# One more order for the norm-forms, the swapped pairs, the next pair's statistics, and the maxima by halves

## The chip, the cores and the metric

The program runs on one core of a Trainium2 chip. Its time is the device time of one execution in microseconds (us), from runs without a profile; one further execution was taken with the hardware profiler, and the rows below come from that one. A core has five engines that run side by side, each in its own order: TensorE (PE, with its weight loads PEld), VectorE (DVE), ScalarE (ACT), GpSimd (POOL) and SyncE (SP), which here only issues transfers (DMAs). They wait for each other by semaphores. An engine that waits lets nothing pass that stands behind.

## The reference

Four blocks follow each other on x, 16 batches of 512 tokens with 256 features; each adds its result to x and begins with a layer norm:

```python
x = x + _L0_attn_a_ref(_layernorm(x, axis=-1), ...)
x = x + _L0_ffn_ref(_layernorm(x, axis=-1), ...)
x = x + _L0_attn_b_ref(_layernorm(x, axis=-1), ...)
x = x + _L0_ffn_ref(_layernorm(x, axis=-1), ...)
...
# attn_a: 16 heads of 16; a second norm inside, rotary pairs, causal
xn = (x - mu) * jax.lax.rsqrt(var + LN_EPS) * ln_gamma + ln_beta
q, k, v = heads(xn @ Wq + bq), heads(xn @ Wk + bk), heads(xn @ Wv + bv)
q, k = apply_rope(q), apply_rope(k)   # x1*cos - x2*sin, x1*sin + x2*cos on neighbours
probs = softmax(masked(q @ k.T / sqrt(16)))
return x + (probs @ v) @ Wo + bo
...
# attn_b: no mask, a bias by distance added to the scores
scores = q @ k.T * scale + pos_bias[:, idx]
return (softmax(scores) @ v) @ Wo.T + bo
...
# ffn: inputs and weights rounded in blocks of 16 to the eight steps of _GRID
gate = fp4_linear(x, w_gate)
y = fp4_linear(x, w_up)
return fp4_linear(silu(gate) * y, w_down)
```

## The kernel before

Each block is a stage of the program with its own buffers, whose names begin with a_, f_, b_ and f_ again; x goes through memory between the stages. The first attention is rotary, the second has a table of biases; one function, `attention`, writes both.

**Attention.** The work of a batch is 32 ticks: 16 heads are handled as 8 pairs of heads, each against 4 tiles of 128 queries. On each engine `body(b)` writes the ticks of batch b, and between them pieces of the neighbouring batches: normalising and projecting batch b+1 and b+2, turning and projecting the output of b-1. At a tick PE makes the score product (`score`, L994) of the two heads f = 0, 1 of the pair into one score tile s_ps with two halves. DVE takes the maximum of each row (`score_max`, L712 in the first attention in one instruction for both halves, L718 in the second, one instruction per half, which adds the table first). The score tile has one buffer, so PE's next product waits until DVE has done both maxima, and DVE's maxima wait until both products are done. Eight ticks later the maxima, turned by PE (`turn_max`, L922) and split in two parts (L726, high and low), are part of the rows of q_stack; a second product (L1026) then gives scores with the keys on the partitions and the maximum already taken away, and ACT takes the exponential (L868). PE weighs the values with it (L1043).

Layer norm in the attentions: DVE makes mean and variance (mv), GpSimd the reciprocal root (rstd, one column per tile, two norms in the first attention), and DVE applies them: `norm_apply` (L677) writes y in the first attention and z in the second; `norm_again` (L686) writes z from y in the first.

Rotary pairs: q and k come as four items i = 0 to 3 (q and k of two halves of the heads). ACT copies an item to plain, SP exchanges neighbouring partitions with two DMAs (`swap_pairs`, L411) into swapped, DVE multiplies by the sine (`rope_sine`, L692), GpSimd splits the result into parts; SP saves the parts to a scratch in memory (`save_item`, L420) and loads them back as the stacks (`load_stack`, L430). In SP's code for batch b, `swap_pairs(b + 1, 3)` stands behind `load_stack(b + 1, 0, 0, ...)`, which waits until the saved parts have landed.

**Feed-forward.** 64 tiles of 128 rows, in pairs. Slot t handles tile t; the even slot (c = 0) and the odd slot (c = 1) of pair i make one pass of a loop of 29 passes (`Fori(1, pairs - 2)`), with two slots ahead of it and some behind. Per tile DVE multiplies gate and up (f_h, L1300, in two parts), rounds h in blocks (h_q L1307, maxima, scale and reciprocal L1312 to L1318, h_norm L1320, h_sum L1325), GpSimd scales it back (L1229), PE turns it and makes the down product (L1458), and DVE adds the residual (f_x_out, L1333, `add_down`), two slots later. The input of pair i+2 is prepared during pair i. In the odd slot: statistics (`z_norm_stats`, L1249 and L1254), GpSimd's root (`z_rstd`, L1222 and L1224), then DVE's f_z with its maxima, scale and reciprocal (`z_apply`, L1261 to L1272) and z divided by its scale (`z_divide`, L1277). In the next even slot: z_sum, z_q and z_dq (L1283 to L1293).

SP's slot is short. In each slot it waits until DVE has done the f_x_out of the same slot (`added`), then issues the load of the residual tile (L1198); in the even slot it next issues the load of the input of pair i+2 (`load_pair`, L1185, as soon as f_z of pair i+1 has been made, since x_in has one buffer), and last the store of the finished tile.

## Time and profile before

| | |
|---|---|
| time, median of 3 runs | 3536.21 us (3530.05 to 3541.29) |
| the profiled execution | 3542.2 us, its span 3540.5 us |
| mean granted TensorE clock | 0.945 |
| PE busy | 3214.2 us (91%) |
| PEld busy | 1902.1 us (54%) |
| DVE busy | 2659.4 us (75%) |
| ACT busy | 2004.6 us (57%) |
| POOL busy | 1057.5 us (30%) |

The span goes from the first instruction to the last. The shares are means over four stages with different limits, so they say little alone: the page's 40 slices show DVE near full only in the two feed-forwards and ACT near full only in the second attention. A granted clock of 1.0 is 2.4 GHz, 0.5 is 1.2 GHz. A busy PE includes instructions that are held up in its pipeline, so it is not PE at its peak.

### The profile page before, as it was taken

Reading aid. Unit: us, or ns where it says so; the run is one execution under the profiler, and the core shown is the slowest. Engines: PE = TensorE matmul, PEld = TensorE weight load, DVE = VectorE, ACT = ScalarE, POOL = GpSimd, SP = SyncE. Lnnn points to the kernel's source line nnn. Section 1 sums busy time; section 2 is a strip of 40 time slices with the busy share of each in tenths; the row PEclk is TensorE's granted clock in tenths of the full one; section 3 lists DMA queues with packets and bytes.
Section 4 is the critical chain, followed back from the end, with each engine's and each line's share of the span. In section 5 each row is a group of like instructions: output and inputs, shape, how many; then the busy total and the mean of one; then the engine's idle time right before and its main releaser. Section 6 shows DMA issues by size and latency. Waiting matters only on the chain. (4 is left out here: it accounts for less than half of the span.)

```text
span 3540.5 us, 63713 instructions
## 1 busy us (share of the span) xinstructions
PE 3214.2 (91%) x18086; PEld 1902.1 (54%) x18086; DVE 2659.4 (75%) x5842; ACT 2004.6 (57%) x3049; POOL 1057.5 (30%) x1253
## 2 busy tenths in 40 slices
PE   5989999999997899999779999999999986999999
PEld 3555555555554577777433444444444433777776
DVE  2566666666755899999367888888888864999997
ACT  1445555555544233333158999999999983333333
POOL 4455555655532122222211121112111100222222
PEclk8799999999997999999769999999999987999999
DMA  5455555555541111111353444444444410111111
GB/s 145 127 142 143 145 155 144 159 143 154 152 124 34 39 44 44 46 49 44 117 155 104 123 132 114 111 131 123 113 116 132 119 40 30 48 47 47 44 44 42
DMA packets 257681, 351.20 MB, mean 99 GB/s; under 512 B 25808, under 2 KB 148560, under 8 KB 257616
## 3 DMA queue, kind: packets, MB, share of 16 engines
q1 hardware_dynamic: 257616, 350.40, 35.1%
q8 instruction: 33, 0.54, 0.1%
q14 instruction: 32, 0.26, 0.0%
HBM read 180.43 MB, written 150.99 MB: 94 GB/s over the span
## 5 line engine op out<-in xcount | busy, mean ns | idle before, releaser
L718 DVE CUSTOM_DVE_ANT_0 b_s_ps<-b_s_ps,b_table 128x512 f32<-128x512 f32 x1024 | 690.0, 715 | 212.1 <-PE b_s_ps L994 191.6
L712 DVE TENSOR_REDUCE a_top<-a_s_ps 128x2 f32<-128x256 f32 (+3 forms) x512 | 421.8, 824 | 260.7 <-PE a_s_ps L1005 260.1
L868 ACT ACTIVATE a_probs<-a_st_ps 128x1024 f32<-128x1024 f32 (+3 forms) x512 | 356.5, 699 | 345.5 <-PE a_st_ps L1026 344.5
L857 ACT ACTIVATE b_st_ps<-b_table 128x1024 f32<-128x1024 f32 x512 | 523.9, 1023 | 10.5
L868 ACT ACTIVATE b_probs<-b_st_ps 128x1024 f32<-128x1024 f32 x512 | 516.5, 1009 | 17.6 <-PE b_st_ps L1026 15.8
L1458 PE MATMUL f_down<-wd_t,f_h_t 128*128 128x256 f32 x1536 | 362.6, 386 | 34.5 <-DVE f_x_out L1333 32.8
L1229 POOL TENSOR_TENSOR f_h_dq<-f_h_q,f_h_scale 128x704 f32<-128x704 f32 x128 | 177.5, 1387 | 674.2 <-DVE f_h_q L1307 674.2
L1389 ACT ACTIVATE f_h_bowl<-f_h_norm 128x704 bf16<-128x704 f32 x128 | 101.1, 790 | 464.3 <-DVE f_h_norm L1320 464.3
L1435 PE MATMUL f_gate<-wgu_t,f_z_t 128*128 128x352 f32 x1024 | 348.2, 463 | 5.2 <-ACT f_z_t L1378 3.0
L1439 PE MATMUL f_up<-wgu_t,f_z_t 128*128 128x352 f32 x1024 | 345.9, 460 | 0.0
L1458 PEld LDWEIGHTS f_down<-wd_t,f_h_t 128*128 128x128 f32 x1536 | 288.6, 191 | 97.6 <-DVE f_x_out L1333 49.7
L994 PE MATMUL b_s_ps<-b_k_stack,b_q_stack 48*128 48x512 f32 x1024 | 251.0, 486 | 72.2 <-DVE b_top L718 64.0
L1043 PE MATMUL b_o_ps<-b_probs,b_values 128*32 128x512 f32 x2048 | 284.1, 628 | 0.3 <-ACT b_probs L868 0.3
L594 POOL TENSOR_SCALAR_AFFINE_SELECT a_probs<-a_probs 128x512 f32<-128x512 f32 x256 | 176.2, 689 | 337.5 <-ACT a_probs L868 337.5
L1026 PE MATMUL b_st_ps<-b_q_stack,b_k_stack 50*128 50x512 f32 x1024 | 261.3, 508 | 8.6 <-ACT b_st_ps L857 8.5
L1439 PEld LDWEIGHTS f_up<-wgu_t,f_z_t 128*128 128x128 f32 x1024 | 195.4, 191 | 109.3 <-issue 1.5
L1435 PEld LDWEIGHTS f_gate<-wgu_t,f_z_t 128*128 128x128 f32 x1024 | 185.5, 191 | 69.7 <-DVE f_h L1300 5.1
L1043 PE MATMUL a_o_ps<-a_probs,a_values 128*32 128x512 f32 (+3 forms) x2048 | 206.2, 477 | 17.6 <-POOL a_probs L594 17.6
L1026 PE MATMUL a_st_ps<-a_q_stack,a_k_stack 50*128 50x512 f32 (+3 forms) x1024 | 220.6, 429 | 0.0
L994 PE MATMUL a_s_ps<-a_k_stack,a_q_stack 48*128 48x128 f32 (+3 forms) x1024 | 193.9, 375 | 26.1 <-DVE a_top L712 23.2
L994 PEld LDWEIGHTS b_s_ps<-b_k_stack,b_q_stack 48*128 48x128 f32 x1024 | 99.4, 190 | 192.2 <-DVE b_top L718 182.3
L1026 PEld LDWEIGHTS b_st_ps<-b_q_stack,b_k_stack 50*128 50x128 f32 x1024 | 98.0, 188 | 185.6 <-issue 104.2
(178 smaller groups left out, 5470.0 us busy)
## 6 DMA issues: line engine op xcount, KB each, us to landing
qk_rows<-a_parts SPq DMA_DIRECT2D x192, 256.0 KB
qk_rows<-b_parts SPq DMA_DIRECT2D x192, 256.0 KB
a_q_stack<-qk_rows SPq DMA_DIRECT2D x128, 192.0 KB, 3.5
a_k_stack<-qk_rows SPq DMA_DIRECT2D x128, 192.0 KB, 4.4
b_q_stack<-qk_rows SPq DMA_DIRECT2D x128, 192.0 KB, 4.0
b_k_stack<-qk_rows SPq DMA_DIRECT2D x128, 192.0 KB, 4.7
a_swapped<-a_plain SPq DMA_DIRECT2D x128, 128.0 KB, 3.3
a_x_in<-in_x SPq DMA_DIRECT2D x16, 512.0 KB, 5.4
```

The lines of the kernel that those rows point to most:

```text
L594: pool.affine_select(out=block, in_=block, compare_op=ALU.is_ge, fill=0.0, base=0, pattern=[[0, G], [1, P]], channel_multiplier=-1).then_i ...
L712: dve.tensor_reduce(out=top[:, g, :].rearrange("p (f c) -> p f c", f=2)[:, :, col], in_=s_ps[:, :, 0:keys_of(qt)], op=ALU.max, axis=AX.X)\
L718: ins = dve.tensor_tensor_reduce(out=s_ps[:, f, :], in0=s_ps[:, f, :], in1=table[:, HT * t + 2 * hp + f, P * qt:P * qt + L], scale=1.0, sc ...
L857: act.activation(st_ps[s % 2][:, :, :], table[:, head:head + 2, P * kt:P * kt + L], ACT.Copy)\
L868: act.activation(probs[:, ko % 2, 2 * pr:2 * pr + 2, first:L], st_ps[s % 2][:, :, first:L], ACT.Exp, scale=SCALE if rotary else 1.0).then_ ...
L994: ins = pe.matmul(s_ps[:, f, 0:keys], q_stack[t][rows, hp, qt * P:(qt + 1) * P], k_stack[t][rows, hp, 0:keys], start=True, stop=True, skip ...
L1026: ins = pe.matmul(st_ps[s % 2][:, f, first:L], k_stack[t][rows, hp, kt * P:(kt + 1) * P], q_stack[t][rows, hp, first:L], start=rotary, sto ...
L1043: ins = pe.matmul(o_ps[VW * j:VW * (j + 1), first:L], values[:, kt, HT * t + G * g + j, :], probs[:, ko % 2, j, first:L], start=(ko == 0), ...
L1229: pool.tensor_tensor(blocks(h_dq[:, c, 0:F]), blocks(h_q[:, :]), spread(h_scale[:, c, :]), ALU.mult)\
L1435: ins = pe.matmul(gate_ps[a][:, 0:HALF], z_t[:, c, j, :], wgu_t[:, j, a * HALF:(a + 1) * HALF], start=(j == 0), stop=(j == DT - 1))
L1439: ins = pe.matmul(up_ps[a][:, 0:HALF], z_t[:, c, j, :], wgu_t[:, j, F + a * HALF:F + (a + 1) * HALF], start=(j == 0), stop=(j == DT - 1))
L1458: ins = pe.matmul(down_ps[:, 0:D], h_t[:, k, :], wd_t[:, k, :], start=(k == 0), stop=(k == FT - 1))
```

## The change

There are four parts.

1. SP, first attention: the exchange of item 3 of batch b+1 is issued ahead of the load of the first stacks of batch b+1.
2. DVE, both attentions: y (or z) of `norm_apply` and z of `norm_again` are made by forms that take rstd as a broadcast second tensor; before, it was a scalar operand per partition.
3. PE and DVE, second attention: the product of half f waits for the maximum of half f of the tick before alone, and the maximum of half f for the product of half f. Two semaphores are added, and the new waits stand inside the loops over f.
4. DVE and GpSimd, feed-forward: the statistics of pair i+2 move from the odd slot to the end of the even slot, the root on GpSimd from the odd to the even slot, and f_z inside the odd slot ahead of h_sum. `z_divide` stays at the end of the odd slot. SP's code is the same.

```diff
@@ sync, attention
                     save_item(b + 1, 1)
...
-                    load_stack(b + 1, 0, 0, at(b, TICKS, 8))
                     if rotary:
                         swap_pairs(b + 1, 3)
+                    load_stack(b + 1, 0, 0, at(b, TICKS, 8))
@@ norm_apply
-                dve.tensor_scalar((y if rotary else z)[:, t, :], x_in[:, t, :], mv[:, t, 0:1], rstd[:, 0, t:t + 1],
-                                  ALU.subtract, ALU.mult).then_inc(normed, 1)
+                dve.scalar_tensor_tensor(out=(y if rotary else z)[:, t, :], in0=x_in[:, t, :], scalar=mv[:, t, 0:1],
+                                         in1=rstd[:, 0, t:t + 1].to_broadcast([P, D]), op0=ALU.subtract,
+                                         op1=ALU.mult).then_inc(normed, 1)
@@ norm_again
-                dve.tensor_scalar(z[:, t, :], y[:, t, :], rstd[:, 1, t:t + 1], None, ALU.mult).then_inc(normed, 1)
+                dve.tensor_tensor(z[:, t, :], y[:, t, :], rstd[:, 1, t:t + 1].to_broadcast([P, D]), ALU.mult)\
+                    .then_inc(normed, 1)
@@ score_max
-                dve.wait_ge(s_done, n + 1)
                 if rotary:
+                    dve.wait_ge(s_done, n + 1)
...
                 else:
-                    dve.sem_inc(gate, 1)
                     for f in range(2):
+                        dve.wait_ge((half_scored, s_done)[f], n + 1)
+                        dve.sem_inc(gate, 1)
...
-                    ins.then_inc(max_done, 1)
+                        ins.then_inc((half_done, max_done)[f], 1)
@@ score
-                since(pe, max_done, n)
+                if rotary:
+                    since(pe, max_done, n)
                 for f in range(2):
+                    if not rotary:
+                        since(pe, (half_done, max_done)[f], n)
...
-                if not rotary:
-                    ins.then_inc(s_done, 1)
+                    if not rotary:
+                        ins.then_inc((half_scored, s_done)[f], 1)
@@ gpsimd, feed-forward slot
-                if c == 1 and has(t, 1, 2 * (pairs - 3) + 1):
+                if c == 0 and has(t, 0, 2 * (pairs - 3)):
                     z_rstd(i + 2)
@@ vector, feed-forward slot
                 if c == 1 and has(t, 1, 2 * (pairs - 3) + 1):
-                    z_norm_stats(i + 2)
+                    z_apply(i + 2)
                 if has(t, 0, NTOK - 1):
                     h_add(t)
                 if has(t, 2, NTOK + 1):
                     add_down(t - 2, c, i - 1)
+                if c == 0 and has(t, 0, 2 * (pairs - 3)):
+                    z_norm_stats(i + 2)
                 if c == 1 and has(t, 1, 2 * (pairs - 3) + 1):
-                    z_apply(i + 2)
                     z_divide(i + 2)
```

DVE in the loop of the feed-forward, kernel before, from the end of the even slot into the odd slot (each row is a line of the code, the operation, and out<-in; REGISTER_ALU and ISA rows are the engine's own bookkeeping of waits):

```order
L1325 SCALAR_TENSOR_TENSOR f_h_sum<-f_h_bowl,f_h_norm 128x704
L1330 ISA
L1333 TENSOR_TENSOR f_x_out<-f_down,f_x_res 128x256
L1298 ISA
L1300 TENSOR_TENSOR f_h<-f_gated,f_up 128x352
L1307 SCALAR_TENSOR_TENSOR f_h_q<-f_h_bowl,f_h_sum 128x704
```

The same place in the changed kernel, where the lines are numbered seven higher:

```order
L1332 SCALAR_TENSOR_TENSOR f_h_sum<-f_h_bowl,f_h_norm 128x704
L1337 ISA
L1340 TENSOR_TENSOR f_x_out<-f_down,f_x_res 128x256
L1254 ISA
L1256 BN_STATS f_stats<-f_x_in 128x6 x2
L1258 REGISTER_ALU
L1261 BN_AGGR f_mv<-f_stats 128x2 x2
L1305 ISA
L1307 TENSOR_TENSOR f_h<-f_gated,f_up 128x352
L1314 SCALAR_TENSOR_TENSOR f_h_q<-f_h_bowl,f_h_sum 128x704
```

The statistics and their means now stand directly behind the even slot's f_x_out, ahead of all of the odd slot.

DVE at the end of the odd slot, kernel before:

```order
L1320 SCALAR_TENSOR_TENSOR f_h_norm<-f_h,f_h_inv 128x704
L1247 ISA
L1249 BN_STATS f_stats<-f_x_in 128x6 x2
L1251 REGISTER_ALU
L1254 BN_AGGR f_mv<-f_stats 128x2 x2
L1324 REGISTER_ALU
L1325 SCALAR_TENSOR_TENSOR f_h_sum<-f_h_bowl,f_h_norm 128x704
L1333 TENSOR_TENSOR f_x_out<-f_down,f_x_res 128x256
L1261 TENSOR_SCALAR f_z<-f_x_in,f_mv,f_rstd 128x256 x2
L1265 TENSOR_REDUCE f_z_amax<-f_z 128x32
```

And in the changed kernel:

```order
L1327 SCALAR_TENSOR_TENSOR f_h_norm<-f_h,f_h_inv 128x704
L1268 TENSOR_SCALAR f_z<-f_x_in,f_mv,f_rstd 128x256 x2
L1272 TENSOR_REDUCE f_z_amax<-f_z 128x32
L1276 ISA
L1277 TENSOR_SCALAR f_z_scale<-f_z_amax 128x32
L1278 REGISTER_ALU
L1279 RECIPROCAL f_z_inv<-f_z_scale 128x32
L1331 REGISTER_ALU
L1332 SCALAR_TENSOR_TENSOR f_h_sum<-f_h_bowl,f_h_norm 128x704
L1340 TENSOR_TENSOR f_x_out<-f_down,f_x_res 128x256
```

Here f_z, its maxima and its reciprocals stand ahead of h_sum and f_x_out, where the statistics stood.

SP in the first attention, kernel before, in the part of a batch in which item 3 is exchanged (qk_rows is the scratch in memory):

```order
L411 DMA a_swapped<-a_plain 64x512 x2
L420 DMA qk_rows<-a_parts 8x16x512 x3
L430 DMA a_q_stack<-qk_rows 48x2x512 x2
L430 DMA a_k_stack<-qk_rows 48x2x512 x2
L411 DMA a_swapped<-a_plain 64x512 x2
L420 DMA qk_rows<-a_parts 8x16x512 x6
```

And in the changed kernel, with the lines one higher:

```order
L412 DMA a_swapped<-a_plain 64x512 x2
L421 DMA qk_rows<-a_parts 8x16x512 x3
L412 DMA a_swapped<-a_plain 64x512 x2
L431 DMA a_q_stack<-qk_rows 48x2x512 x2
L431 DMA a_k_stack<-qk_rows 48x2x512 x2
L421 DMA qk_rows<-a_parts 8x16x512 x6
```

The last exchange stands ahead of the two stack loads.

## Rows read from the trace of the kernel before

**Rows 1.** Windows: length; busy PE, PEld, DVE, ACT, POOL; clock, DMA share, GB/s.

```profile
300.00:1000.00 700.00, 654.54 (x5351) 411.14 (x5347) 468.15 (x795) 372.06 (x663) 387.60 (x485) 0.98 0.54 150
1200.00:1650.00 450.00, 437.54 (x1890) 320.11 (x1889) 417.22 (x816) 153.06 (x315) 110.80 (x106) 1.00 0.15 46
2000.00:2800.00 800.00, 757.01 (x4076) 327.96 (x4075) 664.52 (x1920) 765.99 (x915) 144.76 (x182) 1.00 0.43 119
```

**Rows 2.** Timeline of DVE, 1399 to 1424: start, duration, instruction, [wait ahead].

```profile
1399.35 0.42 DVE L1333 TENSOR_TENSOR f_x_out<-f_down,f_x_res 128x256 f32<-128x256 f32 x1
...
1406.67 0.73 DVE L1261 TENSOR_SCALAR f_z<-f_x_in,f_mv,f_rstd 128x256 f32<-128x256 f32 x2 [0.53 <-POOL f_rstd L1224]
...
1416.50 0.42 DVE L1333 TENSOR_TENSOR f_x_out<-f_down,f_x_res 128x256 f32<-128x256 f32 x1
1416.84 0.51 DVE L1300 TENSOR_TENSOR f_h<-f_gated,f_up 128x352 f32<-128x352 f32 x1
...
1421.02 0.74 DVE L1249 BATCH_NORM_STATS2 f_stats<-f_x_in 128x6 f32<-128x256 f32 x2
```

**Rows 3.** Timeline of PE in the same stretch.

```profile
1416.97 2.86 PE L1458 MATMUL f_down<-wd_t,f_h_t 128*128 128x256 f32 x12 [0.48 <-DVE f_x_out L1333]
```

**Rows 4.** Timeline of SP's queue in the same stretch.

```profile
1417.15 0.33 SPq L1198 DMA_DIRECT2D f_x_res<-x_after_a  x1
1417.81 0.38 SPq L1185 DMA_DIRECT2D f_x_in<-x_after_a  x1
```

**Rows 5.** The input load's line: count, shortest, middle, longest ns, first to last; landing.

```profile
L1185 SPq FUSED_REGOPS  x58: 37/37/42, 1194.8 to 3490.0; - x58
...
DMA to landing us min/median/max: 2.5/3.0/3.3
```

**Rows 6.** Waits of the whole span: us in total, times, longest.

```profile
DVE a_rope_s L692 <- DMA a_swapped<-a_plain: 81.1, 32, 13.6
...
PE a_misc L956 <- DVE a_next_values L699: 25.1, 14, 3.7
```

**Rows 7.** Timeline of SP's queue, 630 to 645.

```profile
640.81 0.78 SPq L430 DMA_DIRECT2D a_k_stack<-qk_rows  x2
641.86 1.17 SPq L411 DMA_DIRECT2D a_swapped<-a_plain  x2
```

**Rows 8.** DMA issues, part 6 of the page.

```profile
a_swapped<-a_plain SPq DMA_DIRECT2D x128, 128.0 KB, 3.3
```

**Rows 9.** Timeline of DVE, 633 to 648.

```profile
634.97 0.69 DVE L692 TENSOR_TENSOR a_rope_s<-a_swapped,a_sin 128x512 f32<-128x512 f32 x1 [1.20 <-DMA a_swapped<-a_plain]
...
645.47 0.69 DVE L692 TENSOR_TENSOR a_rope_s<-a_swapped,a_sin 128x512 f32<-128x512 f32 x1 [1.71 <-DMA a_swapped<-a_plain]
```

**Rows 10.** Timeline of PE, 644 to 648.

```profile
646.55 0.66 PE L956 MATMUL a_misc<-ident,a_heads_out 128*128 128x128 f32 x4 [0.96 <-DVE a_next_values L699]
```

**Rows 11.** Windows, first and last of eight; columns as in rows 1.

```profile
194.00:201.00 7.00, 6.06 (x28) 4.16 (x32) 4.89 (x8) 2.23 (x4) 3.53 (x4) 0.52 0.42 119
...
1023.00:1038.00 15.00, 12.67 (x65) 7.88 (x65) 5.78 (x9) 4.36 (x7) 4.24 (x5) 0.54 0.51 149
```

**Rows 12.** Lines 677 and 726: count, ns shortest, middle, longest, first to last.

```profile
L677 DVE TENSOR_SCALAR a_y<-a_x_in,a_mv,a_rstd x64: 396/1238/1501, 14.3 to 964.7; 128x256 f32<-128x256 f32 x64
L677 DVE TENSOR_SCALAR b_z<-b_x_in,b_mv,b_rstd x64: 394/409/525, 1734.4 to 2770.4; 128x256 f32<-128x256 f32 x64
L726 DVE TENSOR_TENSOR a_m_parts<-a_m_turn,a_m_parts x64: 268/426/1101, 80.4 to 1107.0; 16x128 fp32r<-16x128 f32 x64
L726 DVE TENSOR_TENSOR b_m_parts<-b_m_turn,b_m_parts x64: 273/275/280, 1797.5 to 2914.9; 16x128 fp32r<-16x128 f32 x64
```

**Rows 13.** Waits of 2000 to 2800.

```profile
ACT b_m_turn L845 <- PE b_misc L922: 15.0, 23, 0.8
```

**Rows 14.** A group of part 5 of the page.

```profile
L994 PE MATMUL b_s_ps<-b_k_stack,b_q_stack 48*128 48x512 f32 x1024 | 251.0, 486 | 72.2 <-DVE b_top L718 64.0
```

**Rows 15.** Timeline of DVE, 1799 to 1806.

```profile
1801.41 0.70 DVE L718 CUSTOM_DVE_ANT_0 b_s_ps<-b_s_ps,b_table 128x512 f32<-128x512 f32 x1 [1.05 <-PE b_s_ps L994]
```

More of the change, by code:

```diff
@@ L311, in attention @@
         s_done, max_done = sem("s_done"), sem("max_done")
+        half_scored, half_done = (None if rotary else sem(n) for n in ("half_scored", "half_done"))
         m_turned, m_copied, m_high, m_low = sem("m_turned"), sem("m_copied"), sem("m_high"), sem("m_low")
```

## The prediction

> **What bounds the kernel now.** I read the slices of busy time first, then one stretch of each stage, then the order of single instructions in that stretch, and the waits last. In the first attention TensorE is busy 654.5 of 700 us, ScalarE 372.1, VectorE 468.2. In the feed-forward TensorE is busy 437.5 of 450 us and VectorE 417.2. In the second attention ScalarE is busy 766.0 of 800 us, TensorE 757.0, VectorE 664.5 [rows 1]. So three stages have three different limits, and each edit is priced in its own stage.
>
> The feed-forward needs a closer look, since two engines stand near full there. A pair of row tiles repeats every 17.15 us: the same addition of the residual (f_x_out) starts at 1399.35 and at 1416.50 [rows 2]. VectorE runs through this pair almost without a gap; its one wait of size is 0.53 us ahead of f_z, for GpSimd's reciprocal root [rows 2]. TensorE waits 0.48 us a pair, ahead of the down product, for f_x_out [rows 3], so its work is 17.15 - 0.48 = 16.67 us. VectorE's chain sets the pair; TensorE is 0.48 us behind it.
>
> The input of the next pair matters as much. SyncE's queue works in order: in the even slot it waits for that slot's f_x_out, which starts at 1416.50 and takes 0.42, issues the residual load at 1417.15 and then the load of x_in at 1417.81 [rows 4]. This load takes 2.5 to 3.3 us to land, 3.0 in the middle, and 58 of the 64 loads are issued inside the loops (29 in each feed-forward) [rows 5]. The statistics that read it start at 1421.02 [rows 2], 3.21 us after the issue. So today the load is used almost as soon as it is there, and what hides it are the seven VectorE instructions between f_x_out and the statistics (f_h twice, h_q, h_amax, h_scale, h_inv, h_norm).
>
> **The feed-forward, part by part.** GpSimd's root is taken one slot earlier, and f_z moves ahead of h_sum in the odd slot. What goes is the 0.53 us wait. What is moved besides keeps its length: statistics, f_z, maximum and reciprocals are the same instructions. ScalarE's square of h, which h_sum needs, was covered by the statistics and is now covered by f_z and its followers.
>
> What comes is a wait. The statistics of pair i+2 now stand directly behind the even slot's f_x_out, but their load is still issued by SyncE only after that same f_x_out. Without the wait VectorE would go on at 1416.84, where f_h starts today [rows 2]. With a landing at 1417.81 + 3.2 = 1421.0 it stands for 1421.0 - 1416.84 = 4.2 us. Behind the waiting statistics are queued all of the odd slot: both halves of f_h, h_q, and so GpSimd's rescaling, TensorE's gate product of the next slot and everything after. Nothing on VectorE can pass. The pair becomes 17.15 - 0.53 + 4.2 = 20.8 us; TensorE's 16.67 us fit into it, so VectorE stays the limit and TensorE waits about 4.1 us a pair. Per pair the loss is 4.2 - 0.53 = 3.65, times 58 = **+212 us**. The ends: landing in 2.5 us gives (3.5 - 0.53) x 58 = +170; landing in 3.3 us plus a wake-up of 0.2 us (my estimate, from the 3.21 above against the middle 3.0), with the root's wait not won, gives 4.5 x 58 = +261. I take 4.2, because the load stands in the same place of the queue as today and the stage moves little data beside it.
>
> **First attention: the exchange of pairs ahead of the stack load.** VectorE waits for swapped pairs 32 times, 81.1 us in all; TensorE then waits 14 times, 25.1 us, for the value addition queued behind that wait on VectorE [rows 6]. One case: SyncE issues the key stack at 640.81 (it waits until the saved parts have landed) and only then the exchange at 641.86 [rows 7]; VectorE stands 1.71 us and starts rope_s at 645.47 [rows 9]; TensorE's turn of the heads stands 0.96 us [rows 10]. In the new order the exchange waits only for what it reads: the item copied by ScalarE and the sine product before it, rope_s at 634.97 with 0.69 us [rows 9]. It can then be issued near 636, over 7 us ahead of its use at 643.8, where the bare wait began, and the middle landing of 3.3 us [rows 8] is hidden. The stack load is pushed back by about 1.2 us of issue [rows 7], for a use four ticks later; I cost that at nothing, and if it came late TensorE's score would wait for it.
>
> The wait costs more than itself. After eight of these waits the granted clock falls: eight stretches, 60 us in all, the first 194 to 201 us and the last 1023 to 1038, run at 0.52 to 0.59, mostly the lower level of 1.2 GHz [rows 11]. With 7 us x 0.48, twice 11 x 0.47, four of 4 us x 0.42 and 15 x 0.46, about 27 us of work at the higher level was lost. Both together are 25 + 27 = 52 us, the upper end; the lower end is 0, if the next late thing (the selection on GpSimd) takes the gap. I take **-45**, near the upper end, because VectorE is late there by more than TensorE waits.
>
> **The norm-forms.** The y form takes 396 ns at best, 1238 in the middle, 1501 at most [rows 12], in a stage where GpSimd is busy 387.6 of 700 us [rows 1]; the z form of the second attention, the same operation, takes 409 in the middle [rows 12]. So y is held up by GpSimd. The new forms read two tensors. A row for such a form under the same conditions is the small subtraction of the maxima: 426 ns in the first attention, up to 1101, against 275 in the second [rows 12]. It is held up as well, so I price the edit at **0**. The bounds: if the new y were free of it, 64 x (1.08 - 0.42) = 42 us of VectorE time would go, of which TensorE sees at most some 9; if nothing changed but the second operand, 64 x 0.03 = 2 us would come.
>
> The Trainium skill, SBUF — State Buffer, Who interferes with whom, states that a VectorE instruction with two SBUF inputs still contends with a GpSimd instruction that reads SBUF. That speaks against this edit, and the 426 against 275 ns agree with it; by the rule the term is 0, and without it up to -9.
>
> **Second attention: the halves.** Per tick the score products wait for both maxima and both maxima for both products. ScalarE, the limit there, waits 15.0 us of 800 for the turned maxima, the largest of its waits [rows 13], and is idle 34 in all [rows 1]. So over some 970 us of full ticks no more than 41 us can be won. In the filling, where nothing else runs, VectorE stands 1.05 us a tick [rows 15]; one half's work can hide about 0.7 of it, 16 times, 11 us. The upper end is -52. On the other side the two products run side by side today: 1024 of 486 ns fit into 251.0 us [rows 14]. One after another they would cost 498 - 251 = +247 at most. But the second is held only where TensorE would have waited anyhow, so I take **-15**, about a quarter of what can be won.
>
> **Sum.** 212 - 45 - 0 - 15 = +152. The profiled execution took 3542.2 us (span 3540.5, the rest around it), 6 above the median of 3536.2. 3542 + 152 = 3694, or **3688 us** against the median.
>
> **Rivals.** (1) The other side: the statistics find their input landed. Then VectorE's pair is 16.62 and TensorE's 16.67 decides, a gain of 0.48 x 58 = 28; with -60 from the attentions the time is 3448. It turns on one thing, that the x_in load is issued at least 3.2 us ahead of the even f_x_out's end. For it: the buffer is free earlier. Against it: each of the loads in [rows 4] stands behind the wait for that f_x_out. 4%. (2) The clock: TensorE now has gaps of 1 to 3 us in each pair, and gaps of this size were followed by the lower level in the first attention [rows 6, 11]. TensorE's spare 4.1 us take up the first such stretch of 4 us (2 lost) but not one of 11 (5 lost): 1 to 2.5 us a pair, +58 to +145, 3746 to 3833. Against it: a slower TensorE closes its own gaps. 15%. (3) The halves run one after another in every tick: +186 (a tick 0.36 us longer, 512 times) instead of -15, 3889; against it, above. 2%. (4) The load lands faster with little beside it, and both attentions gain fully: 170 - 52 - 52 = +66, 3602. 6%. (5) The change does nothing measurable, the gains in the attentions paying for the feed-forward: 3536. 1%.
>
> **How the numbers follow.** My forecast has 72%: 3630 to 3770, its ends from +170 to +261 in the feed-forward against -97 to -20 in the attentions, the corners cut. About half of rival 2 lies inside as well, so the range holds 8 in 10. About 0.3% (11 us) is what a measurement of this kernel tells from no change. Faster is rival 1, 4%; same is rival 5, 1%; the rest, 95%, is slower.
>
> **What would show it.** In the changed profile: VectorE's f_stats waits for the DMA of f_x_in some 58 times, about 4 us each, some 240 us in all; the pair is 20.8 us; f_z's wait for the root is gone; VectorE is busy some 80% in that stage instead of 93. The clock there stays at 1.00 or, by rival 2, falls in it. Rope_s waits 16 times fewer, and the turn of the heads no longer waits for the values. y stays near 1.1 us. The first score product of the second attention starts before the second maximum ends. I am wrong in the main if f_stats does not wait.

## The result and the profile after

The changed kernel takes 3649.57 us (median of 4 runs, 3647.15 to 3654.32) against 3533.13 us (4 runs, 3528.66 to 3541.29). The ratio is 1.0329, with a 95% interval of 1.0305 to 1.0352, so it is slower by 116 us. The forecast was 3688 us within 3630 to 3770. The direction, the cause and the range held; the size was 152 and came out at 116.

The profiled execution has a span of 3648.8 us, 108 more than before. Where it went can be read from one row per feed-forward, the register step ahead of each input load inside the loop. It is run 29 times, so first to last are 28 pairs. These are the rows of the kernel before, then of the changed one, from the view of the load's line (count, shortest, middle and longest ns, first to last start):

```profile
L1185 SPq MOVE f_x_in<-x_after_a x29: 29/29/29, 1194.8 to 1675.0; - x29
L1185 SPq MOVE f_x_in<-x_after_b x29: 29/29/29, 3009.8 to 3490.1; - x29
```

```profile
L1192 SPq MOVE f_x_in<-x_after_a x29: 29/29/29, 1143.6 to 1715.3; - x29
L1192 SPq MOVE f_x_in<-x_after_b x29: 29/29/29, 3021.9 to 3594.3; - x29
```

A pair took (1675.0 - 1194.8) / 28 = 17.15 us and now takes (1715.3 - 1143.6) / 28 = 20.42 us, in the second feed-forward 20.44. The same four numbers split the rest: the first loop begins 51 us earlier, so the first attention is shorter by that much. Each loop is longer by 92 us. From the end of the first loop to the begin of the second, which is the second attention with the ends of the feed-forwards, it was 1334.8 us and is 1306.6, so 28 less. After the last row there are 50 us before and 54 now. -51 + 92 - 28 + 92 + 4 = +109, the 108 of the span. The row stands ahead of the stall of its own pass, so the stall of each loop's last pass is not in the 92: one lies in the 28, which would be 31 without it, and the other makes most of the 4.

The three stretches of [rows 1] in the changed kernel (same columns; since the stages have shifted, a window holds another part of its stage):

```profile
300.00:1000.00 700.00, 670.74 (x5558) 423.06 (x5556) 476.18 (x814) 383.58 (x682) 401.64 (x491) 1.00 0.56 155
1200.00:1650.00 450.00, 390.14 (x1587) 278.24 (x1586) 348.55 (x683) 130.41 (x264) 80.72 (x88) 0.95 0.13 38
2000.00:2800.00 800.00, 762.15 (x4165) 353.57 (x4163) 684.99 (x1969) 779.18 (x934) 148.85 (x188) 1.00 0.44 123
```

In the feed-forward VectorE is busy 348.6 of 450 us (77%) instead of 417.2 (93%), TensorE 390.1 instead of 437.5, and the clock is 0.95 instead of 1.00. In both attentions the limiting engine is busier: TensorE 670.7 of 700 instead of 654.5, ScalarE 779.2 of 800 instead of 766.0.

The timeline of VectorE around the moved statistics (start, duration, instruction, wait ahead) answers to [rows 2]:

```profile
1408.06 0.42 DVE L1340 TENSOR_TENSOR f_x_out<-f_down,f_x_res 128x256 f32<-128x256 f32 x1
1412.36 0.75 DVE L1256 BATCH_NORM_STATS2 f_stats<-f_x_in 128x6 f32<-128x256 f32 x2 [3.88 <-DMA f_x_in<-x_after_a]
1413.26 0.25 DVE L1261 BATCH_NORM_AGGREGATE f_mv<-f_stats 128x2 f32<-128x6 f32 x2 [0.15 <-DVE f_stats L1256]
1413.47 0.52 DVE L1307 TENSOR_TENSOR f_h<-f_gated,f_up 128x352 f32<-128x352 f32 x1
...
1417.68 0.73 DVE L1268 TENSOR_SCALAR f_z<-f_x_in,f_mv,f_rstd 128x256 f32<-128x256 f32 x2
```

SyncE's queue in the same place answers to [rows 4], and TensorE's next product to [rows 3]:

```profile
1408.71 0.33 SPq L1205 DMA_DIRECT2D f_x_res<-x_after_a  x1
1409.37 0.38 SPq L1192 DMA_DIRECT2D f_x_in<-x_after_a  x1
1410.02 0.36 SPq L1213 DMA_DIRECT2D x_after_ffn<-f_x_out  x1
```

```profile
1414.05 1.60 PE L1443 MATMUL f_gate<-wgu_t,f_z_t 128*128 128x352 f32 x4 [2.01 <-DVE f_h L1307]
```

f_x_out starts at 1408.06, the load of x_in is issued at 1409.37, and the statistics start at 1412.36, 2.99 us after the issue, having waited 3.88 us. The first half of f_h waits behind them until 1413.47, and TensorE's gate product, which needs that f_h, stands 2.01 us. The wait of 0.53 us ahead of f_z is gone. The waits of the whole span (us in total, times, longest) show how often:

```profile
DVE f_stats L1256 <- DMA f_x_in<-x_after_b: 121.4, 30, 6.8
DVE f_stats L1256 <- DMA f_x_in<-x_after_a: 121.0, 30, 7.2
...
DVE a_rope_s L695 <- DMA a_swapped<-a_plain: 41.5, 21, 13.6
```

Of the 242.4 us for f_stats, 14 belong to the first load of each feed-forward, which the kernel before had too; the 58 others are 3.9 us each. rope_s waits 41.5 us in 21 places, where it was 81.1 in 32 [rows 6].

The line that writes y and z in the changed kernel answers to [rows 12]:

```profile
L678 DVE SCALAR_TENSOR_TENSOR a_y<-a_x_in,a_mv,a_rstd x64: 465/550/1501, 14.3 to 920.0; 128x256 f32<-128x256 f32 x64
L678 DVE SCALAR_TENSOR_TENSOR b_z<-b_x_in,b_mv,b_rstd x64: 466/479/821, 1776.7 to 2788.5; 128x256 f32<-128x256 f32 x64
```

y takes 550 ns in the middle where it took 1238; the forecast had it near 1.1 us. The forecast also had a pair of 20.8 us and 16 waits of rope_s fewer, where the profile has 20.4 us and 11.

### The profile page after: what moved, and what is told of

Same layout as the page of the kernel before. It is cut to its first block and busy times, and to the rows that moved or that the text cites. A ratio compares the mean times of both kernels' runs of the same rounds, so it can differ in the third digit from the quotient of the medians.

```text
span 3648.8 us, 64225 instructions
## 1 busy us (share of the span) xinstructions
PE 3262.1 (89%) x18086; PEld 1952.6 (54%) x18086; DVE 2655.8 (73%) x5842; ACT 2006.3 (55%) x3049; POOL 1036.8 (28%) x1253
## 5 line engine op out<-in xcount | busy, mean ns | idle before, releaser
L1443 PE MATMUL f_gate<-wgu_t,f_z_t 128*128 128x352 f32 x1024 | 385.9, 503 | 128.7 <-DVE f_h L1307 127.4
L1447 PE MATMUL f_up<-wgu_t,f_z_t 128*128 128x352 f32 x1024 | 387.7, 506 | 0.0
L1001 PE MATMUL b_s_ps<-b_k_stack,b_q_stack 48*128 48x512 f32 x1024 | 288.2, 443 | 18.3 <-DVE b_top L722 14.7
L1447 PEld LDWEIGHTS f_up<-wgu_t,f_z_t 128*128 128x128 f32 x1024 | 218.6, 213 | 132.0 <-issue 40.8
L1256 DVE BATCH_NORM_STATS2 f_stats<-f_x_in 128x6 f32<-128x256 f32 x128 | 48.1, 418 | 242.4 <-DMA f_x_in<-x_after_b 121.4
```

What stands on the lines that cost most here:

```text
L1001: ins = pe.matmul(s_ps[:, f, 0:keys], q_stack[t][rows, hp, qt * P:(qt + 1) * P], k_stack[t][rows, hp, 0:keys], start=True, stop=True, skip ...
L1443: ins = pe.matmul(gate_ps[a][:, 0:HALF], z_t[:, c, j, :], wgu_t[:, j, a * HALF:(a + 1) * HALF], start=(j == 0), stop=(j == DT - 1))
L1447: ins = pe.matmul(up_ps[a][:, 0:HALF], z_t[:, c, j, :], wgu_t[:, j, F + a * HALF:F + (a + 1) * HALF], start=(j == 0), stop=(j == DT - 1))
```

## Each part alone

The theory was the sum of the forecast: the feed-forward loses, the exchange and the halves win, the norm-forms are worth nothing. The rival was that the parts act on each other, or that the norm-forms, whose y fell so far, pay for the first attention. Each part was put into the kernel before by itself. The kernel before was measured again beside each group of runs, and every run is compared with the median of its own group.

**The feed-forward alone** (the three edits of DVE and GpSimd of the change, nothing else):

```diff
-                if c == 1 and has(t, 1, 2 * (pairs - 3) + 1):
+                if c == 0 and has(t, 0, 2 * (pairs - 3)):
                     z_rstd(i + 2)
...
-                    z_norm_stats(i + 2)
+                    z_apply(i + 2)
...
+                if c == 0 and has(t, 0, 2 * (pairs - 3)):
+                    z_norm_stats(i + 2)
...
-                    z_apply(i + 2)
                     z_divide(i + 2)
```

> The kernel before with the feed-forward's part alone: statistics, root and f_z moved, everything else as before. Theory (the load of x_in is issued only behind the even slot's f_x_out, so the statistics stand for it): the changed kernel's loops are longer by 3.28 us in each of 58 pairs, so +184 to +190 us here, 3533 + 187 = 3720, with f_stats waiting some 3.9 us a pair. Rival (the stage's loss comes partly from what the attentions leave behind, such as the state of the clock): the loops gain or lose against the 20.42 us a pair of the changed kernel, and the four parts alone do not add up to +116.

Measured: 3728.02 us against 3545.64, ratio 1.0513 (1.0416 to 1.0609), about +182 us. The pair takes 20.49 and 20.40 us, and f_stats waits for its load as in the changed kernel. The loss is all in this part; by the pairs none of it comes from what the attentions leave behind.

**The exchange alone:**

```diff
-                    load_stack(b + 1, 0, 0, at(b, TICKS, 8))
                     if rotary:
                         swap_pairs(b + 1, 3)
+                    load_stack(b + 1, 0, 0, at(b, TICKS, 8))
```

> The kernel before with the exchange of item 3 ahead of the stack load, alone. The changed kernel's first attention is 51 us shorter. Theory A (the exchange pays for all of it): -45 to -52, about 3484; the stretches at the lower clock are gone, and y still takes about 1.2 us. Theory B (the norm-forms, whose y fell from 1238 to 550 ns in the middle, pay for it): -10 or less, 3523 or more, and the stretches at the lower clock stay. Theory C (half and half): -25, 3508.

Measured: 3493.1 us against 3545.64, ratio 0.9861 (0.9773 to 0.9949), about -49 us; the first loop begins at 1143.2 us as in the changed kernel. That is theory A; y, in its old form here, still takes 1240 ns in the middle, so it has no part in it. Two of its rows, from the whole span's waits and a window of the stretch of [rows 1]:

```profile
DVE a_rope_s L692 <- DMA a_swapped<-a_plain: 41.4, 21, 13.6
```

```profile
300.00:1000.00 700.00, 667.88 (x5536) 421.21 (x5538) 482.40 (x811) 382.35 (x679) 389.89 (x488) 1.00 0.56 154
```

The turn of the heads no longer waits for the values at all (25.1 us before, [rows 6]). The granted clock is 1.00 over the 700 us where it was 0.98. To see what the two prices of the forecast gave, here is the stretch from one rope_s to the same one thirteen batches later, before and with the exchange early (columns as in [rows 1]); TensorE does the same number of instructions in it:

```profile
181.25:1013.57 832.32, 775.02 (x6286) 486.78 (x6288) 549.87 (x928) 436.39 (x780) 454.24 (x567) 0.98 0.53 148
```

```profile
168.87:969.17 800.30, 761.42 (x6286) 479.63 (x6286) 553.40 (x928) 436.34 (x779) 454.60 (x568) 1.00 0.56 154
```

The stretch is 32 us shorter. Counted in windows of one microsecond, TensorE's idle time in it fell from 57.5 to 38.9 us, and the sum of what was missing from the full clock from 20.5 to 3.4. The two together are 36 us; they overlap in part, since an idle microsecond can lie in a stretch at the lower clock. Of the rest of the 52 us, 12 are won ahead of this stretch and 7 behind it. Ahead of it a wait of TensorE for values queued on VectorE behind the exchange shrinks; before, then with the exchange early:

```profile
57.17 2.08 PE L942 MATMUL a_misc<-a_w_v,a_zt 128*128 128x256 f32 x4 [8.18 <-DVE a_next_values L699]
```

```profile
51.26 2.08 PE L942 MATMUL a_misc<-a_w_v,a_zt 128*128 128x256 f32 x4 [2.25 <-DVE a_next_values L699]
```

In the kernel before, 62 us from 64 us on run at the lower clock. By one comparison that costs next to nothing there: in the kernel before with the load early, which comes further below and has the same first attention, they run at 1.00, and the same rope_s starts at 179.96 instead of 181.25. The windows of the two:

```profile
64.00:126.00 62.00, 54.44 (x261) 35.84 (x261) 28.77 (x44) 17.12 (x32) 25.47 (x31) 0.51 0.44 119
```

```profile
64.00:126.00 62.00, 55.44 (x267) 36.12 (x267) 27.69 (x43) 17.12 (x32) 25.47 (x31) 1.00 0.42 113
```

**The norm-forms alone:**

```diff
-                dve.tensor_scalar((y if rotary else z)[:, t, :], x_in[:, t, :], mv[:, t, 0:1], rstd[:, 0, t:t + 1],
-                                  ALU.subtract, ALU.mult).then_inc(normed, 1)
+                dve.scalar_tensor_tensor(out=(y if rotary else z)[:, t, :], in0=x_in[:, t, :], scalar=mv[:, t, 0:1],
+                                         in1=rstd[:, 0, t:t + 1].to_broadcast([P, D]), op0=ALU.subtract,
+                                         op1=ALU.mult).then_inc(normed, 1)
```

(and `norm_again` in the same way)

> The kernel before with the norm-forms alone. By theory A: within 10 us of before (3523 to 3538), whatever y takes. By theory B: -40 to -51, about 3487. On y itself: if the form with a second tensor is what is no longer held up, y takes about 550 ns here too with GpSimd's work at the same places; if y fell only because the exchange moved it away from GpSimd's work, it stays near 1.2 us here and falls in the run with the exchange alone.

Measured: 3556.0 us against 3545.64, ratio 1.0028 (0.9991 to 1.0065): no difference that can be told. y falls to 848 ns in the middle, and z of the second attention rises from 409 to 481. So y is helped by the form, though less than in the changed kernel. The place of the exchange alone left it at 1240 ns, so the rest comes with both together; how, no run here shows.

**The halves alone** (both waits, as in the change):

```diff
-                since(pe, max_done, n)
...
                 for f in range(2):
+                    if not rotary:
+                        since(pe, (half_done, max_done)[f], n)
...
                     for f in range(2):
+                        dve.wait_ge((half_scored, s_done)[f], n + 1)
...
```

> The kernel before with the waits by halves in the second attention, alone. Theory (a half's product and the other half's maximum now overlap, and ScalarE's waits for turned maxima shrink): -28 as between the two feed-forward loops of the changed kernel, 3505. Rival (part of the 28 is due to the norm-form of that stage or to the first attention's other clock): between -5 and -20. Rival (the products no longer run side by side, the tick grows): slower than before by 2 us or more.

Measured: 3516.17 us against 3545.64, ratio 0.9917 (0.9881 to 0.9954), about -29 us. The part between the two loops takes 1310.7 us instead of 1334.8.

The four together: 182 - 49 + 10 - 29 = +114, where the whole change gave +116. The intervals of the four together are some 50 us wide to either side, so the runs alone show little of how the parts act on each other. The profiles show more, stage by stage: the pair of the feed-forward alone and the begin of the first loop with the exchange alone are those of the changed kernel, and the norm-forms alone shorten neither. Only the part between the loops gains some 7 us more in the changed kernel than with the halves alone (31 without the stall that lies in it, against 24). That part differs by up to 8 us between profiles of kernels with the same code there, so this is no sign that the parts act on each other.

## The feed-forward's stall, moved by steps

If the loss is nothing but the place of the load in SyncE's queue, it must follow that place. Four runs moved the load, one of them in the kernel before, and a fifth left the feed-forward as it was.

**The other three parts without the feed-forward** (z_rstd, z_norm_stats and z_apply back in their old places):

```diff
-                if c == 0 and has(t, 0, 2 * (pairs - 3)):
+                if c == 1 and has(t, 1, 2 * (pairs - 3) + 1):
                     z_rstd(i + 2)
...
                 if c == 1 and has(t, 1, 2 * (pairs - 3) + 1):
-                    z_apply(i + 2)
+                    z_norm_stats(i + 2)
...
-                if c == 0 and has(t, 0, 2 * (pairs - 3)):
-                    z_norm_stats(i + 2)
...
+                    z_apply(i + 2)
                     z_divide(i + 2)
```

> The changed kernel with the feed-forward as before (exchange, norm-forms and halves stay). Theory: the parts add, so the exchange's and the halves' gains are left, 49 + 29 less at most 10 for the norm-forms: 3533 - 75 = 3458 (3452 to 3465); the pair takes 17.15 us. Rival (gains of the attentions overlap or the norm-forms cost more with the exchange): 3470 or more.

Measured: 3456.08 us against 3540.55, ratio 0.9772 (0.9733 to 0.9812), about -81 us. The pair is 17.15 us again.

**The load early**, in the changed kernel:

```diff
             def slot(t, c, i):
+                if c == 0 and has(t, 0, 2 * (pairs - 3)):
+                    sp.wait_ge(z_done, i + 2)
+                    sp.sem_inc(dma_gate, 1)
+                    load_pair(i + 2)
                 if has(t, 0, NTOK - 1):
                     if has(t, 2, NTOK - 1):
                         sp.wait_ge(added, t - 1)
...
-                if c == 0 and has(t, 0, 2 * (pairs - 3)):
-                    sp.wait_ge(z_done, i + 2)
-                    sp.sem_inc(dma_gate, 1)
-                    load_pair(i + 2)
```

> The changed kernel with SyncE's load of x_in for pair i+2 issued at the head of the even slot, when f_z of pair i+1 is made, ahead of the wait for the even slot's f_x_out. Theory (the place of the load in SyncE's queue is all of the loss): f_stats waits no more, VectorE's pair is 20.43 - 3.93 = 16.50 us, and TensorE's 16.67 us a pair becomes the limit: 3650 - 58 x 3.76 = 3432. Rival (VectorE's new order has another late thing, such as ScalarE's square ahead of h_sum, that the stall covered): the pair stays near 17.15 us, 3460, no better than the old order. Rival (the load is late in any place): above 3600.

Measured: 3414.17 us against 3540.55, ratio 0.9643 (0.9621 to 0.9664): 126 us faster than before, and some 240 faster than the changed kernel. The load's line, one place in SyncE's queue and on VectorE, and a window inside the loop:

```profile
L1192 SPq MOVE f_x_in<-x_after_a x29: 29/29/29, 1125.1 to 1588.1; - x29
```

```profile
1243.69 0.38 SPq L1192 DMA_DIRECT2D f_x_in<-x_after_a  x1
```

```profile
1249.56 0.42 DVE L1340 TENSOR_TENSOR f_x_out<-f_down,f_x_res 128x256 f32<-128x256 f32 x1
1249.89 0.74 DVE L1256 BATCH_NORM_STATS2 f_stats<-f_x_in 128x6 f32<-128x256 f32 x2
```

```profile
1165.00:1545.00 380.00, 380.00 (x1671) 283.40 (x1670) 364.40 (x718) 137.50 (x281) 84.28 (x92) 1.00 0.15 48
```

The load is issued 5.9 us ahead of the start of the f_x_out behind which the statistics stand (6.3 us ahead of its end), and they follow it without a wait. A pair takes (1588.1 - 1125.1) / 28 = 16.54 us. TensorE shows no gap in 380 us. So the new order of VectorE is better than the old by 0.61 us a pair, once its input is there in time. The wait of 0.53 us for the root, which is gone, makes most of that; where the rest comes from was not tried. This is what rival 1 of the prediction described, and its condition, the issue at least 3.2 us ahead, is what the changed kernel lacks.

**The load first behind the same wait** (ahead of the residual load, in the changed kernel):

```diff
                     if has(t, 2, NTOK - 1):
                         sp.wait_ge(added, t - 1)
                         sp.sem_inc(dma_gate, 1)
+                if c == 0 and has(t, 0, 2 * (pairs - 3)):
+                    sp.wait_ge(z_done, i + 2)
+                    sp.sem_inc(dma_gate, 1)
+                    load_pair(i + 2)
+                if has(t, 0, NTOK - 1):
                     sp.dma_start(x_res[:, c, :], src_tile[t, :, :]).then_inc(res_loaded[c], 16)
-                if c == 0 and has(t, 0, 2 * (pairs - 3)):
-                    sp.wait_ge(z_done, i + 2)
-                    sp.sem_inc(dma_gate, 1)
-                    load_pair(i + 2)
```

> The changed kernel with the load of x_in behind the same wait for the even slot's f_x_out as before, but issued ahead of the residual load instead of behind it. It is issued 0.66 us earlier (1408.71 instead of 1409.37). Theory (the stall is the issue plus a landing of 3.0 us): f_stats waits 3.93 - 0.66 = 3.27 us a pair, 3650 - 38 = 3612. Rival (TensorE's lower clock in the stage carries part of the loss): a change of less than half of that, 3631 or more. Rival (the clock is what the gap starts, and a shorter gap frees it): 3600 or less.

Measured: 3602.87 us against 3540.55, ratio 1.0183 (1.015 to 1.0216), about 50 us better than the changed kernel by the ratios, where 38 were expected.

**The load last** (behind the store; its old place ahead of the store goes):

```diff
                     sp.dma_start(dst_tile[t - 2, :, :], x_out[:, c, :]).then_inc(stored[c], 16)
+                if c == 0 and has(t, 0, 2 * (pairs - 3)):
+                    sp.wait_ge(z_done, i + 2)
+                    sp.sem_inc(dma_gate, 1)
+                    load_pair(i + 2)
```

> The changed kernel with the load of x_in issued behind the store instead of ahead of it, some 0.6 us later. Theory (each pair costs 16.5 us plus the stall, the stall being issue and landing): the stall grows from 3.93 to 4.5 us, the pair from 20.42 to 21.0, 3650 + 35 = 3685. Rival (the load's landing shortens or the clock takes up the difference): less than +15. Rival (the longer gaps of TensorE bring the clock to its lower level for long): more than +60.

Measured: 3667.68 us against 3549.22, ratio 1.035 (1.0318 to 1.0381), within the interval of the changed kernel's (1.0305 to 1.0352), and 18 us above it by the medians. The expectation of +35 missed; its first rival said that the landing would shorten. The profiles show that it did. Here are the landing times and the waits, of load first and of load last:

```profile
DMA to landing us min/median/max: 2.5/2.7/2.9
```

```profile
DVE f_stats L1256 <- DMA f_x_in<-x_after_b: 98.0, 30, 7.0
```

```profile
DMA to landing us min/median/max: 2.5/2.7/2.9
```

```profile
DVE f_stats L1256 <- DMA f_x_in<-x_after_b: 130.1, 30, 7.0
```

In both the load lands in 2.7 us in the middle, where it takes 3.0 in the changed kernel, between residual load and store. So both stalls are 0.3 us shorter than the place of the issue alone would make them. With the first wait of each row taken off, (98.0 - 7.0) / 29 = 3.14 and (130.1 - 7.0) / 29 = 4.24 us, and 3.95 in the changed kernel ((121.4 - 6.8) / 29). The pairs of the same feed-forward, the second, from the load's line as above, are 19.63, 20.74 and 20.44 us. What is left of a pair without its stall is 16.49, 16.50 and 16.49 us. The time follows the stall, with nothing else of size in it. By its total of some 3600 us, load first would also fit the rival in which a shorter gap frees the clock, and its clock did come free; the pair says otherwise, since its 0.81 us less are the 0.81 us of the stall, some 0.5 from the earlier issue and 0.3 from the landing.

That also settles the clock. These are 380 us of the loop in the changed kernel, with load last and with load first:

```profile
1184.00:1564.00 380.00, 332.11 (x1335) 236.45 (x1334) 293.22 (x577) 109.51 (x221) 68.33 (x75) 0.94 0.13 39
```

```profile
1176.00:1556.00 380.00, 321.15 (x1316) 228.90 (x1315) 287.33 (x565) 106.82 (x217) 66.87 (x75) 0.96 0.13 39
```

```profile
1173.00:1553.00 380.00, 327.93 (x1397) 234.01 (x1396) 305.93 (x601) 111.76 (x230) 71.96 (x79) 1.00 0.13 41
```

The granted clock is 0.94, 0.96 and 1.00 (0.91, 0.97 and 1.00 in the second feed-forward), and the 16.5 us are the same. The clock falls, as rival 2 had it, but it takes only time in which TensorE would have waited. Why load last, with the longer stall, shows a higher clock than the changed kernel stays open.

**The load early in the kernel before:**

```diff
             def slot(t, c, i):
+                if c == 0 and has(t, 0, 2 * (pairs - 3)):
+                    sp.wait_ge(z_done, i + 2)
+                    sp.sem_inc(dma_gate, 1)
+                    load_pair(i + 2)
...
-                if c == 0 and has(t, 0, 2 * (pairs - 3)):
-                    sp.wait_ge(z_done, i + 2)
-                    sp.sem_inc(dma_gate, 1)
-                    load_pair(i + 2)
```

> The kernel before with the load of x_in issued at the head of the even slot, nothing else changed. Theory (in the old order seven VectorE instructions hide the load): within 5 us of before, the pair stays 17.15 us. Rival (the old order too started its statistics on the landing, since they began 3.21 us after the issue): up to 0.2 us a pair less, -12 us.

Measured: 3540.38 us against 3540.55, ratio 1.0009 (0.9988 to 1.003); the pair is 17.15 us. The old order did not wait for its load: the statistics began 3.21 us after the issue because h_norm, ahead of them on VectorE, ended then, and their row in [rows 2] shows no wait.

## The halves by one side, and the norm-forms once more

**Only TensorE's side of the halves** (the product of half f waits for the maximum of half f; VectorE still waits for both products):

```diff
                 for f in range(2):
+                    if not rotary:
+                        since(pe, (half_done, max_done)[f], n)
...
-                    ins.then_inc(max_done, 1)
+                        ins.then_inc((half_done, max_done)[f], 1)
```

> The kernel before with one side of the halves alone: TensorE's product of half f waits for that half's maximum, while VectorE's maxima still wait for both products. Both sides gave -29 us (0.9917). Theory A (what pays is that the first product of the next tick runs beside the second maximum, so the two products no longer start together): most of it, -20 to -29. Theory B (what pays is that VectorE starts its first maximum behind one product): -8 or less. Theory C (both are needed, each alone only shifts the wait): within 5 us of before.

Measured: 3542.54 us against 3549.22, ratio 0.9982 (0.9964 to 0.9999), and the part between the loops takes 1337.6 us (1334.8 before). So this side gives some 6 us by the runs (0 to 13 by the interval) and none by the profile; of theories A, B and C, A is out. B and C are not told apart, since VectorE's side alone wasn't run. ScalarE's wait for the turned maxima over the whole span, before, with one side, and with both:

```profile
ACT b_m_turn L845 <- PE b_misc L922: 55.9, 33, 32.5
```

```profile
ACT b_m_turn L846 <- PE b_misc L923: 55.6, 33, 32.1
```

```profile
ACT b_m_turn L847 <- PE b_misc L924: 41.2, 17, 29.0
```

33 waits stay with one side and become 17 with both. The first exponential comes 36.6 us after the first maximum instead of 40.7, so the filling gains 4 us; from the first to the last exponential it is 1109.3 us instead of 1129.4, so the rest, 20 us, comes from the full ticks (both by one profile each).

**The early load again, and with the old norm-forms** (the second one with this edit):

```diff
-                dve.scalar_tensor_tensor(out=(y if rotary else z)[:, t, :], in0=x_in[:, t, :], scalar=mv[:, t, 0:1],
-                                         in1=rstd[:, 0, t:t + 1].to_broadcast([P, D]), op0=ALU.subtract,
-                                         op1=ALU.mult).then_inc(normed, 1)
+                dve.tensor_scalar((y if rotary else z)[:, t, :], x_in[:, t, :], mv[:, t, 0:1], rstd[:, 0, t:t + 1],
+                                  ALU.subtract, ALU.mult).then_inc(normed, 1)
```

(and `norm_again` in the same way)

> The changed kernel with the load of x_in at the head of the even slot, once more, beside the same kernel with the old norm-forms. Theory: 0.964 of before, 3414 as measured, whatever the norm-forms do. Both theories on the norm-forms expect the same of this run; the difference to the next one decides.

> The same with norm_apply and norm_again in the old forms (tensor_scalar with rstd as a scalar operand). Theory (the norm-forms are worth nothing, since VectorE is not the limit of either attention): within 7 us of the run with the new forms. Rival (the old y, held up to 1.24 us by GpSimd, costs in the first attention now that the exchange is out of the way): 10 to 25 us longer. Rival (the new forms' longer z costs): 10 us shorter.

Measured: 3421.76 (0.9651, 0.9626 to 0.9675) and 3420.73 (0.9637, 0.9612 to 0.9662) against 3549.22. No worth of the norm-forms can be told with the exchange out of the way, either; the intervals leave room for some 12 us in either direction. The early load is confirmed as faster than both kernels.

## Why the prediction came out as it did

- **What bounds the feed-forward, and the stall: right in kind, too large in size.** f_stats waits 58 times behind the even slot's f_x_out for a load that is issued after it, and all behind it waits along. The term was 3.65 us a pair and measured 3.27 (20.42 - 17.15). The step that was mis-sized is the landing at issue + 3.2 us. It took the 3.21 us between issue and statistics in [rows 4] and [rows 2] for a landing with a wake-up; but there nothing waited for the load, as the early load in the kernel before shows. With the 3.0 us of [rows 5] alone the stall would have been 4.0, and 3.9 was measured. What goes besides was 0.65 us (17.15 - 16.50) instead of 0.53. Over 58 pairs +212 became +190.
- **TensorE's 16.67 us** as the limit of rival 1 was a little high: 16.54 with the load early.
- **The exchange: right in cause, and in size partly by luck**, -45 against -49 alone (-52 in its profile). Both parts that were added, the wait and the lost clock, went; rope_s waits in 11 places less, not in 16. But the 45 was priced on the waits and the clock in the batches and in one stretch behind them, and there it gave 32 us and at most 7 more. The other 12 came from the start of the stage, where a wait of 8.2 us that stood in no term of the sum shrank to 2.3.
- **The norm-forms: the 0 was right, the step to it was not.** y was to stay near 1.1 us and fell to 0.55. No difference could be told, which fits a stage in which TensorE is the limit, 654.5 of 700 us against VectorE's 468.2 [rows 1]; up to some 10 us either way are not excluded. The Trainium skill (SBUF — State Buffer, Who interferes with whom) says that a VectorE instruction with two SBUF inputs still contends with a GpSimd instruction that reads SBUF. The rows of the last section agree that the two still hold each other up, y to 1.38 us or the addition beside it to 1.73; that y would be the one to wait was read from the 426 against 275 ns of [rows 12], and there it failed.
- **The halves: too small.** -15 against -29 alone. The filling gave 4 us where up to 11 were seen, and the full ticks 20 where up to 41 were. The bounds held; the step that was mis-sized is the quarter of them that was taken, a choice without a row behind it. It measured about half.
- **The sum.** +152 against +116. The feed-forward's 190 by its pairs with the exchange and the halves as measured alone give 190 - 49 - 29 = +112, 40 less than the forecast: 22 in the feed-forward, 14 in the halves, 4 in the exchange. The 4 us from there to +116 lie well within the intervals. All three misses point the same way, and the range took them up.
- **The rivals.** Serial halves, a faster landing and no effect did not come. The clock did fall in the feed-forward, to 0.95 over the window of [rows 1], but nobody paid for it there. Rival 1 failed here on the one condition it named.

Of the halves the profile shows what was looked for. In the filling of the second attention, TensorE's next product starts at 1844.47, while VectorE's second maximum runs from 1844.28:

```profile
1844.28 0.73 DVE L722 CUSTOM_DVE_ANT_0 b_s_ps<-b_s_ps,b_table 128x512 f32<-128x512 f32 x1
```

```profile
1844.47 1.44 PE L1001 MATMUL b_s_ps<-b_k_stack,b_q_stack 48*128 48x512 f32 x2 [1.00 <-DVE b_top L722]
```

## What to carry to other kernels

Before an instruction is moved earlier, look for the issue of the load that feeds it: what hides a transfer is the work between its issue and its use, and the queue that issues it does not move along. If the load can be issued when its buffer comes free, rather than behind an unrelated wait in the same queue, the move becomes a gain: here 3414 instead of 3650 us. A wait is worth its own length and what TensorE's clock loses after it, so count both, but only on the engine that sets the end, and not as a plain sum, since they overlap. The longest stretch at the lower clock here, 62 us in the filling of the first attention, cost next to nothing by the one comparison that there is.

## What was not expected of the hardware

The same load lands in 3.0 us in the middle when it is issued 0.66 us behind another load and ahead of a store, and in 2.7 when it is first, last or alone, in the runs above. No run here tells whether the load ahead or the store behind does it.

VectorE and GpSimd trade waits. Two pairs of rows show it, y on VectorE and the addition that splits the rotated items on GpSimd. In the kernel before:

```profile
576.96 1.50 DVE L677 TENSOR_SCALAR a_y<-a_x_in,a_mv,a_rstd 128x256 f32<-128x256 f32 x1
```

```profile
576.85 1.47 POOL L584 TENSOR_TENSOR a_parts<-a_qk,a_parts 128x512 fp32r<-128x512 f32 x1
```

In the changed kernel:

```profile
544.37 0.47 DVE L678 SCALAR_TENSOR_TENSOR a_y<-a_x_in,a_mv,a_rstd 128x256 f32<-128x256 f32 x1
549.44 0.48 DVE L678 SCALAR_TENSOR_TENSOR a_y<-a_x_in,a_mv,a_rstd 128x256 f32<-128x256 f32 x1
551.64 1.38 DVE L678 SCALAR_TENSOR_TENSOR a_y<-a_x_in,a_mv,a_rstd 128x256 f32<-128x256 f32 x1
```

```profile
544.25 1.73 POOL L585 TENSOR_TENSOR a_parts<-a_qk,a_parts 128x512 fp32r<-128x512 f32 x1
...
551.45 1.28 POOL L585 TENSOR_TENSOR a_parts<-a_qk,a_parts 128x512 fp32r<-128x512 f32 x1 [1.04 <-ACT a_parts L843]
```

Both kernels start y 0.1 to 0.2 us behind the same addition. Before, y took 1.50 us and the addition 1.47. Now y is done in 0.47 us and the addition takes 1.73, 0.45 more than the 1.28 that it takes elsewhere; at 551.64 it is the other way again, with y at 1.38. So the hold between the two engines remained with the new form. In most batches of the changed kernel two of the four y take 0.47 or 0.48 us, and the GpSimd instruction beside each is longer (1.73 us for the addition, 0.90 for the selection that takes 0.63 elsewhere); the two others take 1.38 and 1.50 us, and the addition beside them its usual 1.27 or 1.28. At 544.37 another VectorE instruction with two inputs (a_m_parts) ends as y begins, before as after, so the form of y is what differs there; why the hold then falls on GpSimd no run tells.
